# Graph attention on one core: order of a row load, a chunk reload and GpSimd's norm tiles at chunk boundaries

### What is the reference?

```python
h = (x @ W.T + b).reshape(N, H, DH).transpose(1, 0, 2)          # N 6144, H 8, DH 64
a = jnp.einsum('hnd,hdk->hnk', h, aw)
scores = leaky_relu(a[:, :, 0][:, :, None] + a[:, :, 1][:, None, :], 0.2)
mask = (adj > 0)[None, :, :]
p = softmax(where(mask, scores, -1e9), axis=2); p = where(mask, p, 0.0)
out = jnp.einsum('hij,hjd->hid', p, h).transpose(1, 0, 2).reshape(N, H * DH)
return layernorm(x + out)                                        # mean and variance over the 512 columns
```

### What was edited?

SyncE's wait-and-load of the next row becomes a function, `next_s`. In the second head of every chunk but the first it is called ahead of the frame, between the store of the finished chunk and the wait for that store that precedes the x reload. The first chunk's x reload moves from the second head into the first one. On GpSimd the five norm tiles go after words 9, 10 and 11 (two, two, one). On ScalarE `deviate` runs ahead of the swing tile's word, and VectorE's `invert_std` two tiles earlier.

```diff
--- before.py
+++ after.py
@@ -305,6 +305,7 @@
 
     frames = CHUNKS * HEADS
     POOL_NORM = 5
+    POOL_NORMS = {9: (3, 4), 10: (5, 6), 11: (7,)}
     LAST = (HEADS - 1) * DH
 
     def tiles_in(b):
@@ -383,6 +384,16 @@
                 sp.wait_ge(mask0_set, j - RAW + 1)
                 sp.dma_start(raw[:, j % RAW, :], adj_tiles[j, :, 0:CHUNK]).then_inc(raw0_loaded[j % RAW], 16)
 
+            def next_s(f, slot):
+
+                sp.wait_ge(pool_words, f * POOL_FRAME + 1)
+                sp.sem_inc(sp_waited, 1)
+                sp.wait_ge(swing_words, f + 1)
+                sp.sem_inc(sp_waited, 1)
+                sp.wait_ge(s_placed, f + 1)
+                sp.sem_inc(sp_waited, 1)
+                load_s(f + 1, slot)
+
             def frame(c, h, f, odd, h_odd, follows, last):
                 splits = splits_next(c, h)
                 masks = masks_in(c, h)
@@ -391,14 +402,8 @@
                     for k in range(RAW):
                         load_raw(c, h + 1, k)
                 if not last:
-
-                    sp.wait_ge(pool_words, f * POOL_FRAME + 1)
-                    sp.sem_inc(sp_waited, 1)
-                    sp.wait_ge(swing_words, f + 1)
-                    sp.sem_inc(sp_waited, 1)
-                    sp.wait_ge(s_placed, f + 1)
-                    sp.sem_inc(sp_waited, 1)
-                    load_s(f + 1, 1 - h_odd)
+                    if h != 1 or not c:
+                        next_s(f, 1 - h_odd)
                     if not splits:
                         sp.wait_ge(tiles_done, f * TILES + RING)
                         sp.sem_inc(sp_waited, 1)
@@ -429,9 +434,6 @@
 
                     for k in range(RAW, 2 * RAW):
                         load_raw(c, h, k)
-                    if h == 1:
-                        sp.wait_ge(g_rest_set, 1)
-                        load_res(c)
                     load_pieces(f, h, 2)
                     for k in range(2 * RAW, masks):
                         load_raw(c, h, k)
@@ -439,6 +441,9 @@
                 if splits:
                     for k in range(RAW if after else 0):
                         load_raw(c, h + 1, k)
+                    if not follows:
+                        sp.wait_ge(g_rest_set, 1)
+                        load_res(c)
                     if splits_next(c, h + 1):
                         for q in range(2):
                             load_pieces(f + 1, h + 1, q)
@@ -465,6 +470,7 @@
             def first_head_done(c, follows):
                 if follows:
                     store(c - 1)
+                    next_s(c * HEADS + 1, 0)
                     sp.wait_ge(stored, c * 16)
                     load_res(c)
 
@@ -653,10 +659,10 @@
                         act.wait_ge(rests_split, PIECES + 2)
                     if masks_from <= a < masks_from + masks:
                         make_mask(c, h, odd, a - masks_from)
+                    if norm and a == SWING_AFTER:
+                        deviate(c - 1)
                     if a == SWING_AFTER and not first_chunk(c):
                         unmasked_swing(f, h, h_odd)
-                    if norm and a == SWING_AFTER:
-                        deviate(c - 1)
                     if norm and a == SWING_AFTER + 1:
                         norm_out(c - 1, range(2))
                 if norm:
@@ -918,7 +924,7 @@
                         take_moments(k - MOMENTS_AT)
                     if norm and 0 < k - MOMENTS_AT <= CT:
                         gather_moments(c - 1, k - MOMENTS_AT - 1)
-                    if norm and k == MOMENTS_AT + CT + 10:
+                    if norm and k == MOMENTS_AT + CT + 8:
                         invert_std(c - 1)
 
             def add_bank(b, between):
@@ -1115,8 +1121,8 @@
                         add_head(f - 1, c - 1, HEADS - 1)
                     if a == 8 and follows and not norm:
                         add_head(f - 1, c, h - 1)
-                if norm:
-                    norm_out(c - 1, range(CT - POOL_NORM, CT))
+                    if norm and a in POOL_NORMS:
+                        norm_out(c - 1, POOL_NORMS[a])
 
             def chunk_done():
                 for b in range(BANKS - 1):
```

### What did one profiled run look like?

The page is one execution under the profiler, slowest core; times in us unless marked ns, Lnnn a source line. Parts: engine busy times, 40 slices in busy tenths (PEclk is TensorE's granted clock), DMA queues, the critical chain, the costliest instruction groups (busy, mean ns, idle before and its releaser), DMA issues.

```text
span 2289.5 us, 86996 instructions
## 1 busy us (share of the span) xinstructions
PE 2267.4 (99%) x37357; PEld 2179.8 (95%) x37357; DVE 2200.2 (96%) x2110; ACT 1857.5 (81%) x1829; POOL 1639.7 (72%) x1011
## 2 busy tenths in 40 slices
PE   9999999999999999999999999999999999999997
PEld 4559999999999999999999999999999999999997
DVE  7789999999999999999999999999999999999998
ACT  2339998987898987899897899897899987777775
POOL 7668999977666666767667766666676767666665
PEclk9999999999999999999999999999999999999999
DMA  8987655541543431544441454341444441211111
GB/s 300 310 268 219 201 166 173 171 155 51 198 147 129 158 128 38 193 147 138 144 151 37 157 166 147 129 157 55 147 156 147 139 142 62 111 46 65 37 37 38
DMA packets 94597, 318.28 MB, mean 139 GB/s; under 512 B 9793, under 2 KB 21185, under 8 KB 88385
## 3 DMA queue, kind: packets, MB, share of 16 engines
q1 hardware_dynamic: 88480, 295.60, 39.4%
q10 hardware_dynamic: 6048, 22.02, 2.8%
HBM read 281.02 MB, written 36.57 MB: 139 GB/s over the span
## 4 chain that ended last, share of the span: by engine, by line
PE 80%; DVE 5%; DMA 4%; POOL 4%; ACT 4%; issue 3%; SPq 0%; POOLq 0%; DVEq 0%; ACTq 0%
PE acc L1225 37%; PE acc L1227 37%; PE s_ps L1148 5%; DVE word L872 4%; POOL word L991 2%; DMA s_sb<-s_rows_dram 1%; ACT word L575 1%; DMA out_dram<-res 1%; DVE moments L882 1%; DMA raw<-adj_t_dram 1%; DMA x_t<-x_t_dram 1%; ACT word L577 1%; POOL res L1093 1%; POOL vals L1003 1%; PE acc L1160 0%
## 5 line engine op out<-in xcount | busy, mean ns | idle before, releaser
L1225 PE MATMUL acc<-vals,word 128*128 x18432 | 2095.2, 220 | 6.0 <-POOL word L991 5.0
L1227 PE MATMUL acc<-vals,word 128*128 x18432 | 2095.1, 220 | 0.0
L1225 PEld LDWEIGHTS acc<-vals,word 128*128 128x128 bf16 x18432 | 1799.8, 98 | 8.8 <-issue 7.9
L1227 PEld LDWEIGHTS acc<-vals,word 128*128 128x128 f16 x18432 | 1804.8, 98 | 0.2 <-issue 0.2
L872 DVE SCALAR_TENSOR_TENSOR word<-s_ps,r_word,mask_bytes_odd 128x1024 f32<-128x1024 f32 x840 | 1012.0, 1275 | 22.5 <-PE acc L1227 20.4
L872 DVE SCALAR_TENSOR_TENSOR word<-s_ps,r_word,mask_bytes_even 128x1024 f32<-128x1024 f32 x848 | 1018.4, 1271 | 15.2 <-PE acc L1227 13.8
L575 ACT ACTIVATE word<-s_sb,neg_r_word 128x1024 f32<-128x1024 f32 x576 | 659.6, 1145 | 193.5 <-PE acc L1227 192.2
L991 POOL TENSOR_TENSOR word<-word,mask_bytes_odd 128x1024 f32<-128x1024 f32 x288 | 581.4, 2021 | 292.3 <-ACT word L577 287.8
L991 POOL TENSOR_TENSOR word<-word,mask_bytes_even 128x1024 f32<-128x1024 f32 x288 | 581.4, 2021 | 217.7 <-ACT word L577 212.2
L577 ACT ACTIVATE word<-word,r_word 128x1024 f32<-128x1024 f32 x576 | 663.1, 1151 | 18.7
L566 ACT ACTIVATE mask_bytes_odd<-raw,step 128x1024 uint8<-128x1024 int32 (+1 forms) x144 | 163.4, 1134 | 5.3 <-DMA raw<-adj_t_dram 5.2
(11 more groups left out here) (102 smaller groups left out, 634.9 us busy)
## 6 DMA issues: line engine op xcount, KB each, us to landing
raw<-adj_t_dram SPq DMA_DIRECT2D x246, 512.0 KB, 3.8
vals<-values_dram SPq DMA_DIRECT2D x40, 1560.0 KB, 6.6
s_sb<-s_rows_dram SPq DMA_DIRECT2D x47, 512.0 KB, 3.7
raw<-adj_t_dram ACTq DMA_DIRECT2D x42, 512.0 KB, 5.7
x_t<-x_t_dram SPq DMA_DIRECT2D x60, 256.0 KB, 5.0
values_dram<-vals SPq DMA_DIRECT2D x8, 1560.0 KB, 6.1
res<-x_dram SPq DMA_DIRECT2D x6, 2048.0 KB, 9.2
h_piece<-h_dram SPq DMA_DIRECT2D x28, 384.0 KB, 4.5
```

The source lines that it names most:

```text
L1225: nc.tensor.matmul(out, hi[:, i * P:(i + 1) * P], v, start=first and place == 0, stop=False, skip_group_check=True)
L1227: last = nc.tensor.matmul(out, lo[:, i * P:(i + 1) * P], v, start=False, stop=True, skip_group_check=True)
```

### What were the times without the change?

| what | value |
|---|---|
| median of 3 executions | 2291.83 us (2291.5 to 2296.44) |
| the profiled execution, its span | 2291.26 us, 2289.5 us |
| busy: TensorE, VectorE, ScalarE, GpSimd | 2267.4, 2200.2, 1857.5, 1639.7 us |
| TensorE idle in the 44 us window of each of the five chunk boundaries | 0.68, 0.68, 0.68, 0.67, 0.68 us |
| TensorE idle in the window after each | 0.31, 0, 0.44, 0.27, 0 us |
| TensorE idle at 224 to 268 us (second head of the first chunk) | 1.31 us |
| ScalarE's copies of the three banks at the end of the first boundary's head begin at | 568.54, 569.50, 570.18 us |
| the same boundary: `shift` made by VectorE; ScalarE's norm tiles; its word for tile 46 | 559.45; 559.65; 561.08 us |
| GpSimd's words for tiles 43 and 46 there | 559.68 and 563.58 us, 2.02 us each |
| first chunk: x reload issued; the next raw tiles issued | 227.49; 230.79 us |

### What did the forecast say?

TensorE was taken to bound the attention part, so only its idle time could be won: 3.4, 1.0 and 1.31 us, summed to 5.7 us, up to 8.1 by missing matmuls. Taking 6.0 us gave 2285.8 us, range 2283.0 to 2289.2.

### What happened to the run time?

The kernel needs nearly the same time, 0.38% less.

The changed kernel takes 2283.41 us (2282.51 to 2287.37), the kernel before beside it 2291.66 us (2291.2 to 2296.65): ratio 0.9962, 95% interval 0.9954 to 0.9971. The difference of the medians is 8.25 us. The profiled spans are 2281.1 and 2289.5 us.

What follows compares the result with a forecast made beforehand.

Steps and rivals of the forecast that it cites:

- the first chunk's reload: First chunk: raw tiles take 8.99 us beside the reload, TensorE loses 1.31 us; moving the reload into the first head wins this.
- the sum: TensorE's idle time over the three kinds of stall, 5.7 us in all; 6.0 us was taken as the gain.
- the count of missing matmuls: Alternative size of the gain: matmuls missing against 779 per window, up to 8.1 us.
- the norm tiles: Second head after each boundary: five GpSimd tiles in a row delay first words; spreading them wins 3.4 us over five boundaries.
- the late row: After boundaries: third head's row, queued behind the 2 MB reload, lands late; issuing it earlier wins 1.0 us together.
- The rival: GpSimd's norm tiles hold TensorE 1.55 us at five boundaries: 7.8 us cost against 5.7 won, 2293.9 us; chance of slower 0.03.

### Why the prediction found the stalls and sized them too small

- The main cause: TensorE stalled in the second head of each chunk, and the change takes that away. These six heads took 44.45 to 45.40 us where an undisturbed one takes 43.61; afterwards all six take 43.60 or 43.61, which is 8.07 us. Of these, 4.2 us were five stalls of 0.84 us behind GpSimd's norm tiles, 2.4 us the short stalls that followed them where the store was late and a row load stood behind the reload of x, and 1.49 us the first chunk's reload beside the raw tiles. The kernel went from 2291.66 to 2283.41 us (ratio 0.9962, interval 0.9954 to 0.9971).
- The forecast was 2285.8 us, 6.0 us faster; 8.25 us were measured. The step that failed is the sum: it added TensorE's idle time in the windows, 5.7 us, and set aside the count of missing matmuls, given as up to 8.1 us, which the 8.07 us bear out. (Redone from the rows of the windows, 137 to 147 matmuls are missing, as a full window has 778 or 779: 7.8 to 8.3 us.) In the trace a matmul's record lasts 220 ns, with an end that the profile models, while the next one starts 56.8 ns later, so a stall shows as idle time only from where the last record ends: every stall is 0.163 us longer than it looks. At the last boundary 0.68 us of idle time and 0.163 make 0.84 us, just what the head lost; in the first chunk 1.31 and 0.163 make 1.47 of 1.49 us; and at a boundary where the following window showed no idle time at all, 0.15 us more had been lost.
- Term by term, the norm tiles were put at 3.4 us where 4.2 were lost, the first chunk's reload at 1.31 us where 1.49 were lost, and the late row at 1.0 us where the short stalls make 2.4: that term was the most mis-sized, as its stalls were many and short. The Trainium skill, Perfetto Trace Analysis, Identifying the Most-Contended Engine, says that the busy share of matmuls is no good measure of how close a kernel is to roofline, because pipelined instructions look smaller in the trace. The trace agrees that this share misleads, with 5.7 us shown as idle for 8.07 lost, but its records look longer than the spacing of the matmuls, 220 for 56.8 ns, and the measurement decides.
- Partly luck: that the whole gain of 8.25 us comes so near to the count. The count left out 0.66 us that are given back elsewhere (below), so the heads account for 7.41 us; in the two profiles an earlier start of the attention part, 0.79 us and no part of the change, makes up for it. The interval of the ratio is 6.6 to 10.5 us of the kernel before, so it holds 7.41 as well.
- Right: GpSimd's five norm tiles (it normalizes finished rows) in a row, 3.80 us, ahead of the next head's first words. With the tiles put back in a row, and all else as changed, five second heads were 0.72 us longer each, 3.6 us, and the kernel took 2287.65 us.
- Half right: the load of the row `s` for the third head, which took 10.36 us to land behind the 2 MB reload of x. Its stalls were real, but it was no term of its own. With the row behind the reload again and the norm tiles spread, ScalarE waited 17.1 us in all for the rows, and the second heads lost 0.28 us; with the norm tiles in a row as well they lost 6.43 us, 2.55 us more than both alone. Spreading the tiles ends them earlier, so the store of the finished rows and everything behind it start 1.9 us earlier against the head's end (2.65 us ahead of it, before 0.77 us): that was enough by itself but for the 0.28 us, and so was the early row. On why the row was late, the Trainium skill, DMA: Bandwidth & Descriptors, Queues, rings and completion order, says that each DMA engine consumes a ring's descriptors in order. The trace fits that, with 10.36 us behind the reload against a median of 3.7 us for such a row.
- Right: the first chunk's reload beside the raw tiles. With it back in the second head that head took 44.91 us in place of 43.61.
- Missed: 0.66 us are given back in the first head of the second chunk. VectorE makes 36 words per head in the first chunk and in the changed kernel is busy for all 44 us of every window from 224 to 532 us, so it has no time to catch up; the stall that was removed had let it. Its reciprocal for the finished head now comes 8.40 us after the head's end (7.05 before), GpSimd waits 3.84 us for it (2.50 before), and GpSimd's next word is late for TensorE. With the reload back in the second head, and so a stall of 1.30 us, the reciprocal came after 7.13 us and the 0.66 us were not lost.
- The rival, that norm tiles ahead of the words for tiles 43 and 46 would stall TensorE by 1.55 us at each boundary, did not come, but not by much: those words ended at 561.5 and 565.0 us, the latter some 0.5 us before the head's last three tiles began (48 matmuls at 56.8 ns before the last one ended near 568.3 us). With the shift (the normalization's additive term) late as before, GpSimd was held up for 2.64 us and the word for tile 46 ended at 566.3 us; TensorE then lost 0.10 us at this boundary and nothing at the other four, and no second head was longer than 43.62 us. So the earlier shift carries 0.1 us at the most.

### What carries over to other kernels?

Where the bounding engine is pipelined, take what a stall costs from the count of its instructions in a window, or from the time between the same instruction of successive loop turns, not from its idle time. A gain with two causes in one chain (a late store, and a load queued behind what follows it) may be had by either; undo both together before giving each a price. When a stall is removed, look for engines that were busy all the time beside it: they lose the time in which they used to catch up.

### What was not expected of the hardware?

TensorE held 56.8 ns from matmul to matmul with a new 128x128 weight load for each one of 130 columns, for whole heads at a granted clock of 1.00 (2.4 GHz). The Trainium skill, TensorE: Matmul & The Clock Gate, Back-to-back issue gap, gives about 81 ns as the sustained figure for 128 columns with weight loads, and an isolated gap that by its formula is an estimate of 56.7 ns here; the measurement decides, and it is the latter.

The start of the attention part moved by up to 2.92 us between profiles of kernels that share the projection, and the first head was once 1.54 us longer; both are larger than the 0.66 us that was given back, which only the times of single heads could show.
